# Where the causal mask of a Mamba-2 mixer is applied: a mask matmul on TensorE, or a clamp on ScalarE and a masked C.B on VectorE

### Which function is being tuned?

```python
dA = dt * A                       # A = -exp(A_log), so dA <= 0
cum = jnp.cumsum(dA.reshape(b, nc, CS, H), axis=2)
Ldec = jnp.exp(cum[:, :, :, None, :] - cum[:, :, None, :, :])
mask = jnp.tril(jnp.ones((CS, CS), bool))
Ldec = jnp.where(mask[None, None, :, :, None], Ldec, 0.0)
scores = jnp.einsum('bcihn,bcjhn->bcijh', Cc, Bc) * Ldec * dtc[:, :, None, :, :]
y_intra = jnp.einsum('bcijh,bcjhp->bcihp', scores, xc)
```

### What was edited?

The mask matmul and its table go; the matmul of the exponents now starts its bank. ScalarE applies Relu to the negated exponents in their bank, which makes the future ones zero, and then Exp of the negated result, which gives 1 there. The zero for the future is put into C.B: VectorE multiplies it by a table of ones and zeros (`past`) as it copies it out of its bank. `keep_cb` so moves from ScalarE to VectorE, for chunk c + 1 between `weigh(n + 2)` and the sum of squares of chunk c; it waits there for the C.B matmul of chunk c + 1.

```diff
                 def exponential(n):
                     w.need("d_full", n + 1)
-                    act.activation(A[n % 2][:], A[n % 2][:], ACT.Exp).then_inc(q["e_done"], 1)
-
-                def keep_cb(c):
-                    w.need("cb_full", c + 1)
-
-                    if c < 2:
-                        w.gone("m_done", QUADS * (c + 3))
-                    else:
-                        w.need("m_done", QUADS * (c - 1))
-                    act.activation(cb[:, c % 2], T[:, 0:P], ACT.Copy).then_inc(q["cb_done"], 1)
+                    act.activation(A[n % 2][:], A[n % 2][:], ACT.Relu, scale=-1.0).then_inc(q["clamped"], 1)
+                    w.need("clamped", n + 1)
+                    act.activation(A[n % 2][:], A[n % 2][:], ACT.Exp, scale=-1.0).then_inc(q["e_done"], 1)
...
                 exponential(0)
-                keep_cb(0)
                 exponential(1)
...
                     if c < NC - 1:
-                        keep_cb(c + 1)
                         exponential(QUADS * c + 4)
...
                     bank = A[n % 2][:].rearrange("p (h t) -> p h t", h=4)
-                    pe.matmul(bank, ident16[:], future16[:].unsqueeze(1).to_broadcast([P, 4, P]), start=True,
-                              stop=False)
-
                     if n % QUADS == 0:
                         pe.wait_ge(rows_in[c % 2], 48 * (BATCH * NC // 2) * w.g + 48 * (NC // 2 * w.b + c // 2 + 1))
-                    pe.matmul(bank, parts[:, toks(c)], signs[:, c % 2, h0:h0 + 4, :], start=False, stop=True)\
+                    pe.matmul(bank, parts[:, toks(c)], signs[:, c % 2, h0:h0 + 4, :], start=True, stop=True)\
                       .then_inc(q["d_full"], 1)
...
+                def keep_cb(c):
+
+                    w.need("cb_full", c + 1)
+                    dve.tensor_tensor(cb[:, c % 2], T[:, 0:P], past[:], ALU.mult).then_inc(q["cb_done"], 1)
...
                     if c:
                         scaled_x(c)
+                    if c == 0:
+                        keep_cb(0)
                     weigh(n)
                     weigh(n + 1)
...
                     weigh(n + 2)
+                    if c < NC - 1:
+                        keep_cb(c + 1)
                     if c:
                         sum_squares(w, c, 1)
                     weigh(n + 3)
```

More of the change, by code:

```diff
@@ L651, in mixer_tables @@
         ones, upto, last_row = s.sb("ones", [P, P]), s.sb("upto", [P, P]), s.sb("last_row", [P, P])
-        zeros, one_hot, future = s.sb("zeros", [P, P]), s.sb("one_hot", [96, GH, P]), s.sb("future", [P, P])
+        zeros, one_hot = s.sb("zeros", [P, P]), s.sb("one_hot", [96, GH, P])
         z_bank = [s.ps(f"z{i}") for i in range(2)]
@@ L694, in _ @@
                                pattern=[[0, P]], channel_multiplier=1).then_inc(built, 1)
-            pool.affine_select(out=future[:], in_=zeros[:], compare_op=ALU.is_ge, fill=FUTURE, base=0,
+            pool.affine_select(out=keep["past"][:], in_=ones[:], compare_op=ALU.is_ge, fill=0.0, base=0,
                                pattern=[[1, P]], channel_multiplier=-1).then_inc(built, 1)
@@ L769, in _ @@
                                          rate[:].to_broadcast([P, HALF, MH]), ALU.mult, ALU.mult).then_inc(a_done, 1)
-            dve.wait_ge(built, 4)
-            dve.tensor_copy(keep["future16"][:], future[:]).then_inc(cast, 1)
             dve.wait_ge(hot, 3)
@@ L785, in mixer @@
     resid, xT_hi, xT_lo, ident, ident16 = (keep[n] for n in ("resid", "xT_hi", "xT_lo", "ident", "ident16"))
-    half_pow, signs, future16, ones = (keep[n] for n in ("half", "signs", "future16", "ones"))
+    half_pow, signs, past, ones = (keep[n] for n in ("half", "signs", "past", "ones"))
     NC = ST
@@ L851, in mixer @@
                    gate=MT, turned=MT + 1, kept=MT + 1, tab=4, cumT=1, part=4, remain=2, gap=2, exps=3, late=1,
-                   cb_full=NC, cb_done=NC, d_full=NC * QUADS, e_done=NC * QUADS, m_done=NC * QUADS,
+                   cb_full=NC, cb_done=NC, d_full=NC * QUADS, clamped=NC * QUADS, e_done=NC * QUADS, m_done=NC * QUADS,
                    y_full=NC * QUADS, from_full=2 * (NC - 1), from_done=2 * (NC - 1), new_full=2 * (NC - 1),
@@ L1213, in last_stage @@
                 high(w, 0, 1)
-            steps(act, "w_hi o_hi tap0 silu gate kept part exps cb_done e_done u_hi sq", step, last_stage)
+            steps(act, "w_hi o_hi tap0 silu gate kept part exps clamped e_done u_hi sq", step, last_stage)
         @block.tensor
@@ L1613, in last_stage @@
                 add_out(w, 0)
-            steps(dve, "tab group_tab taps remain gap late x_dt x_late m_done from_done y_done s_done u_done sq_sum "
+            steps(dve, "cb_done tab group_tab taps remain gap late x_dt x_late m_done from_done y_done s_done u_done sq_sum "
                        "mean o_lo out_done", step, last_stage)
@@ L1821, in program @@
             keep["skip"], keep["ones"] = m.sb("skip", [P, MH]), m.sb("ones", [P, 2])
-            keep["future16"] = m.sb("future16", [P, P], BF16)
-            m.sb("to_512", [P, 104])
+            keep["past"] = m.sb("past", [P, P])
+            m.sb("to_512", [P, 40])
             mixer_tables(nc, keep, *(a[n] for n in ("w_dt", "dt_bias", "a_log", "conv", "norm", "d_skip")))
```

### Where does the old version spend its time?

The page is one execution under the profiler, slowest core; times in us unless marked ns, Lnnn a source line. Parts: engine busy times, 40 slices in busy tenths (PEclk is TensorE's granted clock), DMA queues, the critical chain, the costliest instruction groups (busy, mean ns, idle before and its releaser), DMA issues. The chain is left out here.

```text
span 3397.4 us, 50579 instructions
## 1 busy us (share of the span) xinstructions
PE 3115.6 (92%) x15612; PEld 2522.7 (74%) x15612; DVE 1965.6 (58%) x3062; ACT 1546.0 (46%) x3028; POOL 1330.8 (39%) x941
## 2 busy tenths in 40 slices
PE   6999999999798789989989989989989989989698
PEld 5888888888676567767767767767767767767586
DVE  5666666666442366566566566566566566566451
ACT  3556555566221535435535535535535535535220
POOL 3343433342122244444444444444444344344221
PEclk9999999999899889989989989989989999989899
DMA  1000000000110111111211211211211211211011
GB/s 62 32 31 31 19 31 12 31 31 1 44 47 18 57 38 51 54 38 48 57 35 48 60 32 48 63 30 47 65 31 45 67 32 42 67 29 39 31 48 46
DMA packets 72693, 138.99 MB, mean 41 GB/s; under 512 B 13152, under 2 KB 14560, under 8 KB 71456
## 3 DMA queue, kind: packets, MB, share of 16 engines
q1 hardware_dynamic: 72480, 136.33, 13.3%
HBM read 133.41 MB, written 2.10 MB: 40 GB/s over the span
## 5 line engine op out<-in xcount | busy, mean ns | idle before, releaser
L1016 POOL TENSOR_TENSOR mx_w_lo<-mx_raw,mx_w_hi 128x512 fp32r<-128x512 f32 x288 | 371.2, 1291 | 425.0 <-ACT mx_w_hi L1087 424.6
L1334 PEld LDWEIGHTS mx_Y<-mx_x_dt,mx_pairs 128*128 128x128 f32 x2048 | 280.3, 203 | 48.4 <-DVE mx_pairs L1486 19.5
L1004 POOL TENSOR_TENSOR mx_u_lo<-mx_u,mx_u_hi 128x512 fp32r<-128x512 f32 x130 | 173.8, 1339 | 352.4 <-ACT mx_u_hi L1072 352.4
L1334 PE MATMUL mx_Y<-mx_x_dt,mx_pairs 128*128 128x64 f32 x2048 | 276.6, 281 | 17.1 <-DVE mx_pairs L1486 17.1
L1072 ACT ACTIVATE mx_u_hi<-mx_u 128x512 fp32r<-128x512 f32 x130 | 82.0, 631 | 437.9 <-DVE mx_u L1422 437.9
L1029 POOL TENSOR_TENSOR mx_skip_x<-mx_x_tok,mx_skip_s 128x1024 f32<-128x1024 f32 x64 | 149.2, 2331 | 276.4 <-DVE mx_y L1505 178.3
L91 PE MATMUL mx_O<-mx_o_hi,mx_u_lo 128*128 128x512 f32 x520 | 224.7, 432 | 25.3 <-DVE mx_mean_square L1434 25.3
L366 POOL TENSOR_TENSOR at_by_cos<-at_by_cos,at_by_sin 128x512 f32<-128x512 f32 x80 | 103.3, 1291 | 351.8 <-DVE at_by_sin L509 351.8
L1087 ACT ACTIVATE mx_w_hi<-mx_raw 128x512 fp32r<-128x512 f32 x288 | 178.9, 627 | 123.6 <-DMA mx_raw<-in_w_mix 122.4
L1452 DVE SCALAR_TENSOR_TENSOR mx_acc<-mx_A,mx_conv_s,mx_acc 128x511 f32<-128x511 f32 (+2 forms) x192 | 143.5, 747 | 144.1 <-ACT mx_acc L1106 139.6
L1452 DVE SCALAR_TENSOR_TENSOR mx_acc<-mx_Y,mx_conv_s,mx_acc 128x511 f32<-128x511 f32 (+2 forms) x192 | 143.6, 748 | 131.9 <-ACT mx_acc L1106 127.4
(11 more groups left out here) (226 smaller groups left out, 8902.2 us busy)
## 6 DMA issues: line engine op xcount, KB each, us to landing
mx_raw<-in_w_mix SPq DMA_DIRECT2D x352, 256.0 KB, 2.6
rope_stage<-in_w_qkv SPq DMA_DIRECT2D x8, 1536.0 KB, 6.4
f_raw<-in_L_gu SPq DMA_DIRECT2D x20, 512.0 KB, 3.3
rope_stage<-in_w_o SPq DMA_DIRECT2D x8, 1024.0 KB, 5.3
f_d_raw<-in_L_d SPq DMA_DIRECT2D x20, 256.0 KB, 2.8
tables_signs<-mx_parts SPq DMA_DIRECT2D x192, 4.0 KB, 1.7
keep_resid<-in_x SPq DMA_DIRECT2D x1, 2048.0 KB, 8.6
out<-keep_resid SPq DMA_DIRECT2D x1, 2048.0 KB, 7.5
```

The costliest lines, as they stand in the source:

```text
L1004: pool.tensor_tensor(u_lo[:, m], u[:, m], u_hi[:, m].bitcast(F32), ALU.subtract)\
L1016: pool.tensor_tensor(w_lo[:, n % WS], raw[:, load_no(w.b, "w", n) % 2], w_hi[:, n % WS].bitcast(F32), ALU.subtract).then_inc(q["w_lo"], 1)
L1334: mm = pe.matmul(Y[k // 2][:, at:at + HW], pairs[:, n % PS, h], x_dt[:, col:col + HW], start=True, stop=True)
```

### What were the times without the change?

| | |
|---|---|
| time, median of 3 (lowest to highest) | 3398.59 us (3395.55 to 3404.29) |
| the profiled execution: time, span of its trace | 3399.09 us, 3397.4 us |
| TensorE matmul busy | 3115.6 us (92%) |
| VectorE busy | 1965.6 us (58%) |
| ScalarE busy | 1546.0 us (46%) |
| GpSimd busy | 1330.8 us (39%) |
| mean granted TensorE clock | 0.959 of full |
| Exp in place on the exponents (L1143), 256 times | 139.6 us |
| mask matmuls (L1311) | 256, median record 379 ns |
| matmuls of the exponents (L1316) | 256, median record 381 ns |

### Faster or slower?

The edit cost 2.9% of the run time.

The changed kernel took 3499.06 us (median of 4, 3496.97 to 3499.39) beside 3397.07 us for the kernel before on the same chip: 1.0292 times as long, 95% interval 1.0279 to 1.0305. It is 102 us slower.

The account below looks back on a forecast made before the run. It took a loop inside each chunk (turn of y, squares, exponents, weighing, mean, output product) as the bound, TensorE only on average. 3399 + 28 (48 ordinary chunks) + 2 (chunks 0) gave about 3430 us, range 3404 to 3458.

Parts of the forecast that it names:

- the gaps of TensorE: Chunks 1 to 3: output product and everything after move by 0.5 to 0.6 us, 48 times, +28 us; no clock loss priced.
- the copy of C.B on VectorE: Behind the weighing in chunks 1 to 3: each copy adds an estimated 0.2 us before the mean; 64 copies move.
- the saved mask matmuls: 256 on TensorE at 0.22 us, 56 us if all on the path; in ordinary chunks removing them saves nothing.
- the Relu delay the weighing: Chunks 1 to 3: Relu ahead of VectorE's weighing delays it about 0.6 us; with C.B's copy the mean comes 0.8 later.
- the forecast of +31: Whole kernel: +28 us from 48 ordinary chunks and +2 from chunks 0, on 3399, given as about 3430 us.
- Chunk 0: VectorE waits for chunk 1's C.B before the fourth quad: first item +0.7 us, second wins about 0.5, 8 times each.
- strongest way to the other side: More VectorE slack elsewhere; TensorE regains half its 56 us in first chunks and at halved clock: 3380 us; faster 0.09.

### Why was the prediction wrong?

The main cause: the change brings two new delays into the loop that sets the time of a chunk (turn of y, weighing on VectorE, mean, output product on TensorE), and, as the larger part, TensorE's clock falls in and behind the gaps that these delays and the missing masks leave. The Relu holds VectorE's weighing back by 0.6 us. VectorE's wait for the C.B matmul of the next chunk, behind that weighing, holds the mean back by 0.6 us too where the Relu is not there to cover it. With the Relu taken out alone (and the decay with it, every weight being 1) the kernel stayed at 3499.4 us, so with the masks gone the C.B delay alone carries the whole cost. With the Relu left in and the copy of C.B moved to where nothing is waited for, it took 3466.7 us, so the Relu alone carries 65 us of it. With both out it took 3399.8 us, beside 3401.2 before on that chip. With idle matmuls in TensorE's gaps and every delay left in, it took 3424.8 us, so 74 of the 102 us went once the clock was held up.

Point by point:

- The prediction priced the gaps of TensorE at their own length and put the clock at nothing. This step made the time wrong. It spoke of the clock only as something that the missing masks would win back. The mean granted clock went from 0.959 to 0.935: (1 - mean clock) x span, the full-speed time withheld, went from 139 to 227 us, part of it while TensorE waited anyway. In one step, chunks 1 and 3 took 1.42 and 2.82 us less once their gaps were filled. That such falls happen stood in the trace of the kernel before: its mean clock was 0.959, and chunk 3 of a first batch item took 18.76 us at 0.91, that of a second one 17.16 us at 1.00.
- It put the copy of C.B on VectorE at 0.2 us in an ordinary chunk, and saw the wait for its matmul in chunk 0 only. This step failed too. In the changed kernel the copy did take 0.21 us from its start to the next, but only as the Relu's delay covers the wait. Without the Relu the wait was 0.58 us; with the masks and no Relu it was 1.01 us and cost 1.09 us in an ordinary chunk. Moved alone, the copy made the kernel 73 us slower. The error stayed out of the sum by luck.
- It took the saved mask matmuls, 56 us in all, to be off the path in ordinary chunks. That was right: with both delays out, chunk 2 took 15.45 us in place of 15.64, so 0.19 of the four masks' 0.88 us. That the whole kernel then came out level with the one before (0.9981 to 1.0012) is in part chance. Ahead of chunk 1 of a second item it won 1.03 us in the mean, and in chunk 3 it lost 2.63 us to the clock. With both delays in, the masks are worth having: put back into the changed kernel, they made it 19 us faster.
- It had the Relu delay the weighing by 0.6 us and move the output product by 0.5 to 0.6 us, 48 times. That was right in mechanism and near in size. The weighing came 0.62 us later and the product 0.68. (It took the pitch of two Exps as half of their joint 1.06 us, 0.53 us; the 1.06 us hold one pitch and one whole Exp of 0.58, so the pitch was 0.48.) With the clock held up by idle matmuls, 28 us stayed beside the forecast of +31. That agreement is partly luck: in one step, at full clock in both kernels, chunks 1, 2 and 3 were late by 1.02, 0.64 and 1.01 us, while the idle matmuls gave chunk 3 of the first items a better clock than it had before (0.98 against 0.91).
- Chunk 0: it forecast +0.7 us for a first batch item and -0.5 us for a second. The means over the eight groups, projections included, were +0.91 and -0.93 us, so the two cancel, about as forecast. VectorE's wait for C.B was 5.66 us there.
- Its strongest way to the other side, a gain of half of the masks' 56 us in the first chunks and where the clock is halved, was not seen: the first chunks came out level, and where the clock had been low it fell further (0.91 to 0.83 in chunk 3 of the first items).

What stays open is how the 74 us divide between the missing masks and the two delays, since both widen the same gaps. Ahead of the third quad of chunk 3 TensorE waited 1.07 us before, 1.50 with the masks gone, 1.68 with the Relu and the masks, and 2.12 with the Relu and no masks. In time, the masks' absence costs 19 us with both delays in, 29 us with the C.B delay alone (3499.4 against 3470.1), and nothing clear of noise without them (3399.8 against 3401.2), though the mean clock was then 0.952 in place of 0.959. The Relu with the masks and without the C.B delay was not run. Nor are the 74 us wholly new loss: the kernel with idle work had 130 us of full-speed time withheld, by (1 - mean clock) x span, 9 fewer than the kernel before.

### What carries over to other kernels?

Work that waits inside a loop of several engines is priced by where it stands in each engine's list, not by its length: a copy of 0.29 us moved from ScalarE to VectorE, in front of a reduction, cost 73 us with everything else as before, since it waits there for a matmul. Two delays may cover each other, so taking out one and seeing nothing does not clear it; take out each and both. Where an engine's clock follows its activity, ask of every removed matmul whether it stood in a gap, and add to the price of a new gap, even one of half a microsecond, a stretch at half speed as a possible cost. Take the granted clock of each stretch from the trace: here it differed between chunks with the same gaps.

### What did the runs show of the hardware?

Behind a wait of 0.59 us the output product of chunk 1 started at half clock; behind the same wait one chunk later it ran at full. The waits ahead of it in the same chunk were longer in chunk 1: TensorE stood idle for 1.76 us in all, against 0.91. Equal gaps do not have equal effects: in the kernel with C.B moved alone, chunk 3 of a second batch item has the same instructions as before and the same gap of TensorE ahead of the third quad (1.06 us against 1.07), but its clock was 0.83 against 1.00 and it took 20.13 us against 17.16.

```profile
2178.37 1.47 PE L1326 MATMUL mx_Y<-mx_x_dt,mx_pairs 128*128 128x64 f32 x8 [1.06 <-DVE mx_pairs L1483]
```

```profile
2172.00:2192.13 20.13, 19.07 (x90) 15.67 (x88) 8.75 (x13) 6.44 (x10) 9.16 (x7) 0.83 0.15 43
```

What differs is the chunk before it, in which TensorE stood idle for 0.72 us in that kernel and for nothing in the other. That this is the reason is not shown: in the kernel before, chunk 3 of a first batch item ran at 0.91 behind a chunk 2 without gaps, and in the kernel with C.B late equal chunks 2 ran at 0.90 and at 1.00.

A Relu among the Exps cost no table load: ScalarE's loads of 1283 ns number the same in both traces (16 at the Exps' first line, 16 at the SiLUs'). The Trainium skill (ScalarE: Activation LUTs, Table sets: the hidden batching unit) says that relu is in every set; the trace agrees. In the changed kernel an activation that waits for the one ahead of it starts 0.61 us after it, and one that needn't, 0.50.
